# Pairing products on a shared stationary tile, blocking the attention transposes by four, and moving the projection biases into the evacuations

## The edit

Four things are changed together. (1) The biases of K, V and Q no longer enter as products: they are laid out once as columns (K, Q) or broadcast to all partitions (V), and added in the evacuation, which is split from one instruction over four banks into four of one bank each. (2) In scores, expansion and contraction the loops are turned so that two consecutive products use the same stationary tile and write two PSUM banks; both banks are evacuated after both groups are complete, and the next pair begins when both are free. (3) The attention-value loop works in eight blocks of four steps: eight transposes, one copy of 1024 columns, eight products. (4) The contraction has three weight buffers in place of two and works on two slices at a time. In the diff the leading indentation is cut.

```diff
-bqs_bf = sA("bqs_bf", [1, DQ], BF16)
...
+bqs_col = sA("bqs_col", [128, 4], F32)
+bk_col = sA("bk_col", [128, 4], F32)
+bv_bc = sA("bv_bc", [128, DQ], F32)
...
+        B.op("vector", lambda e: e.tensor_add(
+            bqs_col[:], bqtc[:, 0:4], bqtc[:, 4:8]), (), [("ve", 1)])
+        B.op("vector", lambda e: e.tensor_add(
+            bqs_col[:], bqs_col[:], bqtc[:, 8:12]), (), [("ve", 1)])
+        B.op("vector", lambda e: e.tensor_add(
+            bqs_col[:], bqs_col[:], bqtc[:, 12:16]), (), [("ve", 1)])
+        mv4 = B.m("ve")
+        B.op("tensor", lambda e: e.matmul(ppB[:], onesf[:], bvrow[:],
+                                          start=True, stop=True),
+             [("ve", max(mv_ones, mv4)), ("sa0", mA0)], [("pe", 1)])
+        mp5 = B.m("pe")
+        B.op("vector", lambda e: e.tensor_copy(bv_bc[:], ppB[:]),
...
-                             xc[:, ct, :], start=(ct == 0), stop=False))(dq, ct, xc),
...
+                             xc[:, ct, :], start=(ct == 0),
+                             stop=(ct == DT-1)))(dq, ct, xc),
+                         w0 if (ct == 0 and dq == 0) else (),
+                         [("pe", 1)] if (ct == DT-1 and dq == 3) else ())
             mp_k = B.m("pe")
-            B.op("scalar",
...
+            for dq in range(4):
+                B.op("scalar",
+                     (lambda rc, dq: lambda e: e.activation(
+                         out=kT[:, rc, dq], in_=kps[:, dq, :],
+                         func=AF.Identity, bias=bk_col[:, dq:dq+1]))(rc, dq),
+                     [("pe", mp_k)], [("se", 1)])
...
-            B.op("vector",
...
+            for sv in range(4):
+                B.op("vector",
+                     (lambda rc, sv: lambda e: e.scalar_tensor_tensor(
+                         out=vv[:, rc*4+sv, :], in0=vps[:, sv, :],
+                         scalar=1.0, in1=bv_bc[:],
+                         op0=OP.mult, op1=OP.add))(rc, sv),
+                     [("pe", mp_v)], [("ve", 1)])
...
-    aT_sb = sB("aT_sb", [128, 2, 256], BF16)
+    aT_sb = sB("aT_sb", [128, 2, 1024], BF16)
...
-            for ch in range(NCH):
-                cs = ch % 2
+            for chp in range(4):
                 for dqt in range(4):
-                    B.op("tensor",
...
+                    for cs in range(2):
+                        ch = 2 * chp + cs
+                        B.op("tensor",
+                             (lambda q, ch, cs, dqt: lambda e: e.matmul(
+                                 scps[:, cs, :],
+                                 qsT[:, q//4, dqt, (q%4)*128:(q%4+1)*128],
+                                 kT[:, ch, dqt, :],
+                                 start=(dqt == 0), stop=(dqt == 3)))(q, ch, cs, dqt),
+                             [("ve", max(sc_free))] if (dqt == 0 and cs == 0) else (),
+                             [("pe", 1)] if (dqt == 3 and cs == 1) else ())
                 mp_sc = B.m("pe")
-                B.op("vector",
...
+                for cs in range(2):
+                    ch = 2 * chp + cs
+                    B.op("vector",
+                         (lambda ch, cs, sl: lambda e: e.scalar_tensor_tensor(
+                             out=scores[:, ch*512:(ch+1)*512], in0=scps[:, cs, :],
+                             scalar=1.0, in1=masks[:, sl, ch*512:(ch+1)*512],
+                             op0=OP.mult, op1=OP.add))(ch, cs, sl),
+                         [("pe", mp_sc), (smk, mmsk), ("se", exp_prev)],
+                         [("ve", 1)])
+                    sc_free[cs] = B.m("ve")
...
-        for st in range(32):
...
+        for blk in range(8):
+            bk = blk % 2
+            atp = atps[bk]
+            for j in range(4):
+                st = blk * 4 + j
+                for qi in range(2):
+                    B.op("tensor",
+                         (lambda st, j, qi, atp: lambda e: e.transpose(
+                             atp[:, (j*2+qi)*128:(j*2+qi+1)*128],
+                             Pq[:, qi, st*128:(st+1)*128], idb_sb[:]))(st, j, qi, atp),
+                         [("ve", atp_free[bk]), ("se", exp_prev)]
+                         if (j == 0 and qi == 0) else (),
+                         [("pe", 1)] if (j == 3 and qi == 1) else ())
             mp_tr = B.m("pe")
             B.op("vector",
-                 (lambda ss, atp: lambda e: e.tensor_copy(
-                     aT_sb[:, ss, :], atp[:, 0:256]))(ss, atp),
+                 (lambda bk, atp: lambda e: e.tensor_copy(
+                     aT_sb[:, bk, :], atp[:]))(bk, atp),
                  [("pe", mp_tr)], [("ve", 1)])
-            at_ready[ss] = B.m("ve")
...
+            at_ready[bk] = B.m("ve")
+            atp_free[bk] = at_ready[bk]
+            for j in range(4):
+                st = blk * 4 + j
+                for tq in range(2):
+                    B.op("tensor",
+                         (lambda st, bk, j, tq: lambda e: e.matmul(
+                             zpn[:, tq, :],
+                             aT_sb[:, bk, (j*2+tq)*128:(j*2+tq+1)*128],
+                             vv[:, st, :], start=(st == 0),
+                             stop=(st == 31)))(st, bk, j, tq),
+                         [("ve", max(at_ready[bk], zevac))]
+                         if (j == 0 and tq == 0) else (),
+                         [("pe", 1)] if (st == 31 and tq == 1) else ())
...
+        for ct in range(DT):
+            for tch in range(2):
+                B.op("tensor",
+                     (lambda bi, tch, ct: lambda e: e.matmul(
+                         gups[:, tch*2, :], gstr[bi][:, ct, :],
+                         x1T[:, ct, tch*512:(tch+1)*512],
+                         start=(ct == 0), stop=(ct == DT-1)))(bi, tch, ct),
+                     [(sgs, mstr), ("sx1T", mx1T),
+                      ("ve", max(bank_free[0], bank_free[2]))]
+                     if (ct == 0 and tch == 0) else (),
+                     [("pe", 1)] if (ct == DT-1 and tch == 1) else ())
+        mp_g = B.m("pe")
+        for ct in range(DT):
+            for tch in range(2):
+                B.op("tensor",
+                     (lambda bi, tch, ct: lambda e: e.matmul(
+                         gups[:, tch*2+1, :], ustr[bi][:, ct, :],
+                         x1T[:, ct, tch*512:(tch+1)*512],
+                         start=(ct == 0), stop=(ct == DT-1)))(bi, tch, ct),
+                     [("ve", max(bank_free[1], bank_free[3]))]
+                     if (ct == 0 and tch == 0) else (),
+                     [("pe", 1)] if (ct == DT-1 and tch == 1) else ())
+        mp_u = B.m("pe")
         for tch in range(2):
-            gsl, usl = tch * 2, tch * 2 + 1
...
             ssl = tch
             B.op("scalar",
-                 (lambda it, gsl, ssl: lambda e: e.activation(
-                     out=silu_sb[ssl][:], in_=gups[:, gsl, :], func=AF.Silu,
-                     scale=gs_col[:, it:it+1]))(it, gsl, ssl),
+                 (lambda it, tch, ssl: lambda e: e.activation(
+                     out=silu_sb[ssl][:], in_=gups[:, tch*2, :], func=AF.Silu,
+                     scale=gs_col[:, it:it+1]))(it, tch, ssl),
                  [("pe", mp_g), ("ve", silu_free[ssl])], [("se", 1)])
             ms_sl = B.m("se")
             B.op("vector",
-                 (lambda it, tch, usl, ssl: lambda e: e.scalar_tensor_tensor(
-                     out=hT[:, it, tch*512:(tch+1)*512], in0=gups[:, usl, :],
+                 (lambda it, tch, ssl: lambda e: e.scalar_tensor_tensor(
+                     out=hT[:, it, tch*512:(tch+1)*512], in0=gups[:, tch*2+1, :],
                      scalar=us_col[:, it:it+1], in1=silu_sb[ssl][:],
-                     op0=OP.mult, op1=OP.mult))(it, tch, usl, ssl),
+                     op0=OP.mult, op1=OP.mult))(it, tch, ssl),
                  [("pe", mp_u), ("se", ms_sl)], [("ve", 1)])
             mvh = B.m("ve")
             silu_free[ssl] = mvh
-            bank_free[usl] = mvh
-            bank_free[gsl] = mvh
+            bank_free[tch*2] = mvh
+            bank_free[tch*2+1] = mvh
...
+            sE("dstr1", [128, IT, 256], BF16),
+            sE("dstr2", [128, IT, 256], BF16)]
...
-        bi = dc8 % 2
+        bi = dc8 % 3
         sd = "sd%d" % bi
-        md = B.dma("gpsimd",
...
+        md_m[bi] = B.dma("gpsimd",
+                         (lambda dc8, bi: lambda e: e.dma_start(
+                             out=dstr[bi][:],
+                             in_=dT_r[:, :, dc8*256:(dc8+1)*256]))(dc8, bi),
+                         sd, [("pe", dstr_free[bi])])
+        if dc8 % 2 == 1:
+            dca, dcb = dc8 - 1, dc8
+            ba, bb = dca % 3, dcb % 3
+            for ts in range(8):
+                for it in range(IT):
+                    B.op("tensor",
+                         (lambda ba, ts, it: lambda e: e.matmul(
+                             dnps[0][:, 0:256], hT[:, it, ts*128:(ts+1)*128],
+                             dstr[ba][:, it, :],
+                             start=(it == 0), stop=(it == IT-1)))(ba, ts, it),
```

(145 more changed lines are left out.)

42 lines of the change are left out of this document (removed).

## The program it belongs to

```python
Q = x @ WQ.T + bQ                      # x: (2, 4096, 2048); WQ: (2048, 2048)
K = (x @ WK.T + bK)                    # WK: (512, 2048), tiled 4 times along features
V = (x @ WV.T + bV)                    # likewise
scores = einsum('btd,bsd->bts', Q, tile(K)); causal mask with -inf
attn = softmax(scores) / sqrt(128)
x = layernorm(x + (attn @ tile(V)) @ proj)
g = (x @ gate_w.T) * gate_s            # gate_w, up_w: (5632, 2048)
u = (x @ up_w.T) * up_s
x = layernorm(x + ((silu(g) * u) @ down_w.T) * down_s)
```

## The kernel as it stood

| what | value |
|---|---|
| time, median of 3 runs | 2193.16 us (2188.15 to 2196.76) |
| profiled execution, its own time | 2196.24 us |
| span of its slowest core | 2194.7 us |
| TensorE busy (products) | 1542.8 us, 70% |
| weight loads busy (overlap the products) | 782.8 us, 36% |
| VectorE / ScalarE / GpSimd busy | 347.9 / 160.0 / 189.6 us |
| mean granted TensorE clock | 0.814 of full |
| bias products K, V, Q (L332, L352, L376), busy | 12.3 + 12.3 + 3.1 us |

### One profiled run, no edit

One profiled execution on the slowest core, in us unless ns is written; L12 is line 12 of the kernel. 1 busy time (PEld: TensorE's weight loads), 2 busy tenths in 40 slices (PEclk: granted clock), 3 DMA queues, 4 the chain that ended last, 5 costly groups with the idle time before them and its releaser, 6 DMA issues. The chain is left out here.

```text
span 2194.7 us, 19578 instructions; the slowest of 8 cores (2166.7 to 2194.7 us)
## 1 busy us (share of the span) xinstructions
PE 1542.8 (70%) x7821; PEld 782.8 (36%) x7922; DVE 347.9 (16%) x487; ACT 160.0 (7%) x184; POOL 189.6 (9%) x199
## 2 busy tenths in 40 slices
PE   2566669944464535356209999999999959999930
PEld 0222224311121212112004444444444438888830
DVE  0000000001423232241300111111111100000035
ACT  0100000000101010010101001111111100000011
POOL 1000000000000010100311111111111100000000
PEclk9788879975656565575559999999999969999975
DMA  9643475045100031310396888888788684584457
GB/s 116 87 60 47 59 94 77 1 93 99 48 0 29 1 105 29 104 30 0 122 146 58 77 75 74 76 78 78 72 79 77 66 109 82 85 130 80 83 191 281
DMA packets 296223, 175.47 MB, mean 80 GB/s; under 512 B 201690, under 2 KB 283843, under 8 KB 291013
## 3 DMA queue, kind: packets, MB, share of 16 engines
q0 software_dynamic: 258240, 106.97, 43.4%
q1 hardware_dynamic: 37894, 67.24, 9.8%
HBM read 247.60 MB, written 29.36 MB: 126 GB/s over the span
## 5 line engine op out<-in xcount | busy, mean ns | idle before, releaser
L718 PE MATMUL gups<-x1T,gstr 128*128 128x512 bf16 x1379 | 317.9, 381 | 74.2 <-DMA x1T<-x1bd 70.5
L800 PE MATMUL dnps<-dstr,hT 128*128 128x256 bf16 x2816 | 308.9, 273 | 17.0 <-DMA dstr<-dTd 17.0
L728 PE MATMUL gups<-x1T,ustr 128*128 128x512 bf16 x1381 | 316.3, 379 | 1.4
L800 PEld LDWEIGHTS dnps<-dstr,hT 128*128 128x128 bf16 x2816 | 276.1, 98 | 51.1 <-issue 18.5
L718 PEld LDWEIGHTS gups<-x1T,gstr 128*128 128x128 bf16 x1408 | 138.0, 98 | 240.9 <-issue 76.5
L728 PEld LDWEIGHTS gups<-x1T,ustr 128*128 128x128 bf16 x1408 | 137.8, 98 | 166.1
L529 PE MATMUL zpn<-vv,aT_sb 128*128 128x512 bf16 x246 | 125.7, 610 | 90.4 <-DVE aT_sb L522 90.4
L327 PE MATMUL kps<-xch,wk_sb 128*128 128x512 bf16 x503 | 126.9, 408 | 84.5 <-DMA xch<-xT 44.4
L743 DVE SCALAR_TENSOR_TENSOR hT<-gups,us_col,silu 128x512 bf16<-128x512 f32 x88 | 66.1, 751 | 609.4 <-PE gups L728 609.4
L468 PE MATMUL scps<-kT,qsT 128*128 128x512 bf16 x249 | 77.4, 466 | 95.9 <-DVE scores L477 90.1
L347 PE MATMUL vps<-wv_sb,xch 128*128 128x512 bf16 x502 | 116.8, 384 | 14.3 <-DMA wv_sb<-wvT 13.3
(11 more groups left out here) (97 smaller groups left out, 684.6 us busy)
## 6 DMA issues: line engine op xcount, KB each, us to landing
gstr<-gTd POOLq DMA_DIRECT2D x44, 512.0 KB, 7.6
ustr<-uTd POOLq DMA_DIRECT2D x44, 512.0 KB, 9.8
dstr<-dTd POOLq DMA_DIRECT2D x8, 2816.0 KB, 22.7
xch<-xT POOLq DMA_DIRECT2D x8, 2048.0 KB, 24.4
wq4b<-wq POOLq DMA_DIRECT2D x16, 512.0 KB, 9.4
masks<-msk SPq DMA_DIRECT2D x8, 1024.0 KB, 10.0
Pq<-prj POOLq DMA_DIRECT2D x16, 512.0 KB, 6.4
xqp<-xq SPq DMA_DIRECT2D x32, 256.0 KB, 3.2
```

The lines of the kernel that those rows point to most:

```text
L718: (lambda bi, tch, gsl, ct: lambda e: e.matmul(gups[:, gsl, :], gstr[bi][:, ct, :], x1T[:, ct, tch*512:(tch+1)*512], start=(ct == 0), stop ...
L728: (lambda bi, tch, usl, ct: lambda e: e.matmul(gups[:, usl, :], ustr[bi][:, ct, :], x1T[:, ct, tch*512:(tch+1)*512], start=(ct == 0), stop ...
L800: (lambda bi, ts, ps, it: lambda e: e.matmul(dnps[ps][:, 0:256], hT[:, it, ts*128:(ts+1)*128], dstr[bi][:, it, :], start=(it == 0), stop=( ...
```

## Forecast, written ahead of the run

TensorE was taken as the bound in expansion and contraction, with evacuation behind it. Terms: 2193 + 86 + 45 + 74 + 15 + 6 + 55 - 95 - 15 = 2364 us, range 2310 to 2430.

## On the chip

The kernel now needs 8.4% more time.

| | before | after |
|---|---|---|
| median of all executions | 2197.86 us (10) | 2380.07 us (9) |
| ratio, after to before | | 1.0839, 95% interval 1.0812 to 1.0865 |
| profiled execution, span of its slowest core | 2196.24, 2194.7 us | 2377.14, 2375.6 us |
| mean granted TensorE clock of that core | 0.814 | 0.832 |
| products busy / weight loads busy | 1542.8 / 782.8 us | 1515.8 / 777.0 us |

The kernel became 8.4% slower. A few executions of several kernels here ran with a lower granted clock on one die and took up to 9% longer; ratios and profiles leave them out.

What follows compares the result with a forecast made beforehand.

Steps and rivals of the forecast that it cites:

- Sharing a stationary tile: Expansion and contraction: weight loads already run underneath the products, a run of sixteen gate products lasting 3.62 us; priced at nothing.
- The bank wait of the expansion: Expansion: the next gate pass waits for both banks after the up pass, 2.0 us in each of 43 rounds, +86 us.
- the far tail above its range: Expansion: the clock drops in the new gaps, putting the kernel above 2450 us; no separate chance given.
- 45 us of bank wait: Contraction: both banks must be emptied after each of 32 row blocks, about 1.4 us each, +45 us.
- 74 us of late weight requests: Contraction: one slice of pairs two, three and four requested only when the previous pair ends, 22.7 plus 2 us each, +74 us.
- 15 us for the first pair: Contraction start: the first pair of weight slices also waits for its second slice, +15 us.
- 6 us of restarts: Contraction: cold restarts of TensorE that come with the weight waits, +6 us.
- Scores +55 us: Attention scores: ping-pong between banks lost, 1.9 us more at each of 24 pair boundaries, and possibly a lower clock; +55 us.
- The fear that they would stay at the lower clock: Attention scores: TensorE, needing 4.22 us for twelve products after a long idle, may stay at its lower clock; within +55 us.
- The value loop, -95 us between bounds of -65 and -130: Attention-value loop: four 1.84 us steps become one block with one wait, 5.3 us at low clock, 3.3 us at high.
- Biases and split evacuations, -15 us: Bias products, 27.7 us busy and partly under transfers, go away; split evacuations mostly hidden; -15 us.

## Looking back

### Why the prediction was right

The forecast was 2364 us, slower with 0.93, and the kernel took 2380.07 us against 2197.86 us, ratio 1.0839. The main cause of the slowdown is that paired products release their buffers in pairs, so that work which had run under TensorE now stands in front of it: 137.0 us in the expansion and 150.4 us in the contraction. With a second set of PSUM banks in the expansion and the old contraction schedule, and all else as changed, the kernel took 2094.3 us, 4.3% less than before.

- **Sharing a stationary tile was priced at nothing: right.** The changed kernel has 7854 weight loads for 7854 products. With a second set of banks, and so freed of the wait, the paired expansion took 614.7 us against 615.3 us before.
- **The bank wait of the expansion was put at 86 us: the wait was right, the term was mis-sized.** It waited 86.9 us, but the stage lost 137.0 us. The forecast added only the gap of 2.0 us and named a falling clock as the far tail above its range. In fact seven or eight products soon after the gap ran at the lower of the two clock levels, 1.2 instead of 2.4 GHz, in 26 of 43 rounds, at 1.69 us each, 44 us. Both shares went when the banks were doubled. The Trainium skill, page "TensorE: Matmul & The Clock Gate", section "A second HAM failure mode: psum-queue depth-cycling", describes short idle spells between groups of products, caused by cycling PSUM banks, that make the clock swing between its two levels; the trace agrees, with 0.94 as the mean granted clock of the stage against 1.00 before. The kernel with two bank sets cycles through twice as many banks but has no gap, and shows 0.99: here the idle spell does it, not the cycling.
- **The contraction was put at 45 us of bank wait, 74 us of late weight requests, 15 us for the first pair and 6 us of restarts, 140 us: right.** It lost 150.4 us (137.8 us in the median core). Late requests made 80 us: with a fourth weight buffer the stage took 409.8 instead of 489.8 us (74 and part of the 6 us forecast). The longer first wait made 22 us (15) and the bank wait 42 us (45); these two are read from the trace and were not run alone. The requests waited for took 31.8, 26.4 and 19.6 us to land, where the forecast had put 22.7 us three times.
- **Scores +55 us: right.** With the paired scores alone in the kernel before, their stage took 53.2 us more on the slowest core and 43.8 us more in the median core. A warm pair took 3.70 us where 2.03 us were needed. The fear that they would stay at the lower clock came true in part: in the changed kernel most pairs behind the gap of 1.8 us ran warm, eight products in 1.89 us, but five of the 32 pairs ran at the low clock, about 5.4 us each, with only that gap before them.
- **The value loop, -95 us between bounds of -65 and -130: near the far bound.** With the blocked loop alone in the kernel before, its stage took 121.8 us less and the kernel 5.5% less. The forecast took the middle of a block at the low clock (5.3 us) and one at the high clock (3.3 us). Both were seen: in the changed kernel the first block of each group of rows took 4.7 to 5.3 us, in part or wholly at the low clock, and all later blocks took 3.35 us. Blocks of 5.3 us throughout would have saved 65 us; the other 57 us are the clock, by this estimate.
- **Biases and split evacuations, -15 us: too little.** The first score product came 35.7 us earlier on the slowest core of this pair of traces, 25.3 us in the median core. On the slowest cores of all traces it stood at 545.9, 548.7 and 537.6 us with the old biases (mean 544.1) and at 510.2, 516.6, 522.8, 519.0 and 530.0 us with the new (mean 519.7), so about -24 us. It was not run alone, and how much of it is the 72 products and how much the transfers is open.

That the sum came within 16 us of the measured time, nearer than its terms, is partly luck. What the forecast missed to the slow side, 51 us in the expansion (44 of them clock) and 10 us in the contraction, was made up by what it missed to the fast side: 27 us in the value loop, which is clock as well, and 9 to 21 us before attention.

### What to carry to other kernels

When a loop is turned so that two results are finished together, list which buffers are released by which last reader: a ping-pong between two buffers is lost when both belong to the same group, and the evacuation, here 1.6 us for 14 us of products, moves onto the path unless there is a second set. Where weight loads already run under the products, as here (98 ns under 216 ns), sharing a stationary tile gives nothing unless the loads disappear and TensorE was waiting for them. A gap can cost more than its length: price the products behind it also at the lower clock (1.69 us behind 26 of 43 gaps here), and price a loop with fewer gaps also with the higher one.

### What the runs showed of the hardware

- The length of a gap alone did not decide the clock. In the expansion the 2.00 us gap was followed by seven or eight slow products in 26 of 43 rounds and by none in 17, and where they came, one to five products at the full rate came first; in the value loop, gaps of 1.01 us every 3.35 us left the clock high, and in the old one gaps of 0.61 us every 1.84 us, with TensorE busy 38.58 of 59.30 us, left it at 0.50 throughout.
- A copy of 1024 bf16 columns from PSUM took 0.69 us where one of 256 took 0.29 us, so four small ones cost 0.47 us more than one large one, apart from their waits.
- The eight 2816 KB loads of the contraction, six of them now issued in twos, landed after a median of 35.3 us; in the kernel before, where six of the eight were issued one at a time, after 22.7 us. With four buffers, where again six were issued in twos, the median was 43.9 us. The last one of the changed kernel, alone, took 19.6 us.
